# Seven to three tiles of lead for the row maxima in the last attention steps, with the chain of three blocks placed later

**Trace summary.** How to read it: one execution, slowest core, us unless ns; L and a number is a source line. 1 busy time by engine, 2 the same in 40 slices (tenths; PEclk the granted TensorE clock), 3 DMA queues, 4 the chain that set the end, 5 groups by cost and what they waited for, 6 DMA issues and landing times.

```text
span 578.4 us, 11528 instructions
## 1 busy us (share of the span) xinstructions
PE 542.9 (94%) x4071; PEld 261.4 (45%) x4071; DVE 525.7 (91%) x752; ACT 472.5 (82%) x829; POOL 155.0 (27%) x206
## 2 busy tenths in 40 slices
PE   4868999999999999999999999879899999999996
PEld 3333222222222222222222234358576888888884
DVE  7989899999999999999999977678876999999996
ACT  2540489999999999999999986848766999999995
POOL 3586104422457144423442342000000000000000
PEclk9978599999999999999999999999889999999999
DMA  6169421444235413443244170032146454454322
GB/s 208 48 187 318 82 81 40 104 112 103 54 70 112 112 58 57 111 112 83 46 99 112 58 239 1 6 118 91 27 106 219 138 155 145 137 154 148 102 80 73
DMA packets 52961, 62.25 MB, mean 108 GB/s; under 512 B 7276, under 2 KB 34684, under 8 KB 52904
## 3 DMA queue, kind: packets, MB, share of 16 engines
q1 hardware_dynamic: 50456, 58.37, 37.8%
q10 hardware_dynamic: 2448, 3.15, 1.5%
HBM read 45.46 MB, written 15.99 MB: 106 GB/s over the span
## 4 chain that ended last, share of the span: by engine, by line
PE 61%; DVE 22%; ACT 9%; issue 3%; DMA 2%; POOL 1%; SPq 1%; ACTq 0%; POOLq 0%; DVEq 0%
PE bank_o L1331 24%; PE bank_e L1313 13%; DVE g_sb L1211 11%; PE bank_m L1303 10%; ACT g_hi L917 6%; DVE g_lo L1219 6%; DVE neg_max L1035 2%; PE bank_o L1340 2%; ACT oT L845 1%; DMA cb<-comb_rows 1%; PE bank_m L1492 1%; PE bank_e L1505 1%; PE bank_e L1502 1%; PE bank_m L1494 1%; PE bank_e L1448 1%
## 5 line engine op out<-in xcount | busy, mean ns | idle before, releaser
L1035 DVE TENSOR_REDUCE neg_max<-bank_m 128x1 f32<-128x1024 f32 x256 | 295.4, 1219 | 8.0 <-PE bank_m L1303 4.5
L838 ACT ACTIVATE prob<-bank_e 128x512 f32<-128x512 f32 x480 | 259.0, 597 | 36.0 <-PE bank_e L1313 30.3
L1331 PE MATMUL bank_o<-prob,Vs 128*32 128x256 f32 (+1 forms) x1968 | 159.0, 401 | 0.9
L1303 PE MATMUL bank_m<-Ks,Qs 48*128 48x512 bf16 x512 | 133.9, 397 | 7.8 <-DMA Ks<-k_rows 3.9
L1313 PE MATMUL bank_e<-Qs,Ks 50*128 50x512 bf16 x480 | 128.2, 392 | 0.0
L1211 DVE TENSOR_TENSOR g_sb<-g_sb,cb 128x512 f32<-128x512 f32 x128 | 83.2, 691 | 14.3 <-ACT g_sb L908 7.2
L917 ACT CAST g_hi<-g_sb 128x512 fp32r<-128x512 f32 x128 | 78.4, 623 | 20.0 <-DVE g_sb L1211 14.0
L908 ACT ACTIVATE g_sb<-bank_m,bias 128x512 f32<-128x512 f32 x128 | 85.7, 688 | 6.1 <-PE bank_m L1494 6.0
L1219 DVE TENSOR_TENSOR g_lo<-g_sb,g_hi 128x512 fp32r<-128x512 f32 x128 | 83.1, 690 | 5.9 <-ACT g_hi L917 0.7
L1331 PEld LDWEIGHTS bank_o<-prob,Vs 128*32 128x32 f32 x1968 | 40.8, 108 | 97.8 <-ACT prob L838 81.2
L1313 PEld LDWEIGHTS bank_e<-Qs,Ks 50*128 50x128 bf16 x480 | 27.3, 94 | 101.4 <-ACT prob L838 99.6
(11 more groups left out here) (169 smaller groups left out, 512.2 us busy)
## 6 DMA issues: line engine op xcount, KB each, us to landing
cb<-comb_rows SPq DMA_DIRECT2D x64, 256.0 KB, 3.3
Qs<-q_rows SPq DMA_DIRECT2D x32, 192.0 KB, 4.0
Ks<-k_rows SPq DMA_DIRECT2D x31, 192.0 KB, 4.4
raw_w<-in_w SPq DMA_DIRECT2D x32, 128.0 KB, 2.6
high_rows<-high_w SPq DMA_DIRECT2D x16, 256.0 KB, 2.1
low_rows<-low_w SPq DMA_DIRECT2D x16, 256.0 KB, 2.7
w_hi<-high_rows SPq DMA_DIRECT2D x16, 256.0 KB, 2.7
w_lo<-low_rows SPq DMA_DIRECT2D x16, 256.0 KB, 2.9
```

The source lines that it names most:

```text
L838: act.activation(prob[:, at:at + wide, :], bank_e[:, bank * TB:(bank + wide) * TB].rearrange("p (a t) -> p a t", t=TB), ACT.Exp, scale=flo ...
L1035: dve.tensor_reduce(neg_max[q][:, r:r + 1], bank_m[r % 2][:, :], AX.X, ALU.max, negate=True).then_inc(max_ok, 1)
L1303: mm = pe.matmul(bank_m[r % 2][:, half * TB:(half + 1) * TB], Qs[q][rows, hh, t * P:(t + 1) * P], Ks[q][rows, hh, :], start=True, stop=True)
L1331: mm = pe.matmul(bank_o[hh * VW:(hh + 1) * VW, cols], Vs[p][:, half * (KT // 2) + at, hh, :], prob[:, (phase * UNITS + u) % RING, cols], s ...
```

**Timings so far.**

| what | value |
|---|---|
| time, median of 3 | 580.18 us |
| profiled execution, its own time | 580.22 us |
| span of its profile | 578.4 us |
| TensorE busy | 542.9 us (94%) |
| VectorE busy | 525.7 us (91%) |
| ScalarE busy | 472.5 us (82%) |
| GpSimd busy | 155.0 us (27%) |
| window 300 to 320 us (in the attention) | TensorE 19.78, VectorE 19.77, ScalarE 19.02 us busy |
| window 340 to 360 us (chain, start of the last step) | TensorE 19.11, VectorE 13.92, ScalarE 13.71 us busy |
| mean granted TensorE clock | 0.97 |

**Reference program.**

```python
h = _layernorm(x) * (1 + ca) + sa                      # x: (2, 1024, 128), 16 heads of 8
scores = einsum('bthd,bshd->bhts', rope(q), rope(k)) / sqrt(8)
attn = softmax(scores, axis=-1)                        # max, exp, sum: one row per query
out = einsum('bhts,bshd->bthd', attn, v).reshape(B, T, C)
x = x + ga * (out @ Wo.T + bo)
h = _layernorm(x) * (1 + cb) + sb
probs = softmax(h @ router_w + router_b)               # top 4 of 16 experts
x = x + gb * sum_e (gelu(h @ w1[e] + b1[e]) @ w2[e] + b2[e]) * combine[:, e]
```

**Modification.** The lead, seven tiles up to step 10, falls by one in each of the steps 11 to 14, to three. Steps 10 to 13 each compute 15 tiles in place of 16 (the one at score 31 falls away), step 14 computes 13 in place of 9, the last at score 25 in place of 17. The chain in step 14 moves from the scores 22, 23, 25, 26, 28 to the scores 27 to 31.

```diff
-CHAIN_IN = {22: (("turn", 0), ("turn", 1)), 23: (("turn", 2),), 25: (("out", 0),), 26: (("out", 1),), 28: (("out", 2),)}
+CHAIN_IN = {27: (("turn", 0), ("turn", 1)), 28: (("turn", 2),), 29: (("out", 0),), 30: (("out", 1),), 31: (("out", 2),)}
...
+def ahead(n):
+
+    return SKEW - max(0, min(4, n - (NSTEP - 6)))
...
             def dve_step(n, p, more=True):
-                for r in range(SKEW, MAXU):
+                for r in range(ahead(n), MAXU):
                     maxima(n + 1, (p + 1) % NBUF, r)
...
                 turn_shift(n + 1, (p + 1) % NBUF)
                 if more:
-                    for r in range(1, SKEW):
+                    for r in range(1, ahead(n + 1)):
                         maxima(n + 2, (p + 2) % NBUF, r)
...
-                tiles = [(n + 1, after, r) for r in range(SKEW, MAXU)]
+                tiles = [(n + 1, after, r) for r in range(ahead(n), MAXU)]
                 if not ending:
-                    tiles += [(n + 2, next_but_one, r) for r in range(SKEW)]
+                    tiles += [(n + 2, next_but_one, r) for r in range(ahead(n + 1))]
...
-                            if j == MAXU - SKEW:
+                            if j == MAXU - ahead(n):
                                 pe.wait_ge(staged[next_but_one], staged_count(n + 2))
```

**After the run.** Change in run time: +1.4%.

The change makes the kernel slower: 589.28 us, the median of 5 runs (587.73 to 590.10), against 579.64 us before (579.16 to 581.29), ratio 1.0144 with an interval of 1.0117 to 1.0172. The predicted range ended at 583.4 us.

The account below looks back on a forecast made before the run. The prediction took VectorE to bound the attention narrowly, with ScalarE close behind; 2.4 us lost in step 14 less 1.0 us gained in steps 10 to 13 made it 1.4 us slower: 581.6 us, between 579.6 and 583.4 us.

Parts of the forecast that it names:

- whether that of step 15 would be in time: Shift of step 15, last step of the attention: comes some 4.5 us later, but expected still in time.
- The gain of the four shorter steps: Steps 10 to 13, one reduction of 1.16 us fewer each: 0.25 us gained per step, about 1.0 us in all.
- VectorE sets the pace by a hair: Attention steps: VectorE's 16 gapless reductions (18.56 us) and transpose (0.20) make a step of about 18.8 us, ScalarE close behind.
- one distance of 18.57 us between two products: From score 20 of step 13 to score 20 of step 14, before: 18.57 us, the guide for the shorter steps' gain.
- The loss at the end of step 14: Step 14 from score 20 on, passed on to the last step: 2.4 us lost in all.
- as forecast (0.8): End of step 14: third output product stands behind score 31, exposing about 0.8 us of VectorE's sum x1.
- 0.5 was forecast: Step 14: the chain waits for the last reduction (1.16 us), of which about 0.5 us is not covered.
- The remaining terms, 0.6 and 0.5 us: Step 14: three more maxima tiles ahead of the chain, 0.6 us; chain work no longer overlapping with exponentials, 0.5 us.

**Why the prediction was wrong.**

**The main cause, a wait that the prediction put at nothing: the shift of the softmax came late for steps 13 and 14.** The prediction asked of the shift only whether that of step 15 would be in time, and counted no wait for steps 13 and 14, whose maxima slip as well. The last maximum of step 14 was done 5.1 us before the step's first score: 1.0 us until the transpose, with the split and a reduction of the step after in it, then 4.0 us for transpose, a store of 1.93 us, a load of 1.57 us. Before the change there was about one tile of time to spare. The change let the last tile of the next step slip from score 17 to scores 21 and 24 of the steps 12 and 13, and TensorE stood idle for 1.06 us and 2.20 us. With these waits taken away (the scores got the shift of a step earlier, all work left in place) steps 13 and 14 took 18.70 us each, and the stretch from step 11 to the end of the attention was 5.2 us shorter than with the change, of 7.7 us that it had lost. The ratio fell from 1.0144 to 1.0054. For step 15 the prediction was right: its first pair waits for the sum x1, not for the shift. The slack could be read from the trace of the kernel before, in SyncE's queue and in TensorE's timeline: the shift's store for step 13 was issued at 304.12 us, and the first score of that step stood at 309.33.

```profile
304.12 0.53 SPq L414 DMA_DIRECT2D shift_rows<-shift_T  x1
309.33 0.38 PE L1313 MATMUL bank_e<-Qs,Ks 50*128 50x512 bf16 x1
```

From the issue to the score it is 3.84 us where the score waits (step 13 with the change), so by this estimate the shift was there at 307.96 and 1.4 us were free. The change made the shift up to 3.7 us later.

**The clock, also missed: 1.35 us.** After the 2.2 us wait the granted clock was 0.66 and 0.50 in the next two stretches of 2 us. With the same wait filled by nine matmuls it stayed at 1.00, and the step was 1.35 us shorter, in the one execution traced. The wait of 2.20 us and 1.35 us of clock are 3.55 of the 3.88 us that the step lost. What lowers the clock, and after how long an idle time, is not shown: filling the wait of 2.2 us kept it up here, and waits of nearly one length had both outcomes (last section).

**The gain of the four shorter steps, predicted 1.0 us, was about 0.1.** A second step that failed reads: "VectorE sets the pace by a hair", with 0.25 us of gain for each of four steps. One reduction of 1.16 us less left the step at 18.79 us (step 11 to 12), and the three stretches from step 11 to 14 together at 56.26 us where no score waited for its shift, against 56.35 before. VectorE was 3.0 us less busy in them and the steps kept their length, so by this TensorE and ScalarE need some 18.7 us a step without it; which of the two holds the step is not shown. The prediction took as its guide one distance of 18.57 us between two products, with one tile fewer (that of score 19) right at its end; over whole steps the gain was not repeated.

**The loss at the end of step 14, predicted 2.4 us, was right: 2.19 us there and 0.43 in the last step.** With the chain moved and the lead left at seven it was 1.13 and 0.42, with TensorE idle for 0.88 us ahead of the first pair of the last step until the sum x1, as forecast (0.8). The other 1.1 us come with the four extra maxima: TensorE stood idle for 0.47 us until the last reduction, where 0.5 was forecast, and began the chain at 349.88 us. The remaining terms, 0.6 and 0.5 us, were not measured one by one. Two extra maxima, with the chain at its old place, made this end 1.25 us longer.

The sum: 1.21 + 3.88 + 2.19 + 0.43 = 7.7 us in the traces. The medians differ by 9.6 and the ratio makes it 8.3 us. The cause of the surplus is open; the part behind the attention is from 200.95 to 205.24 us long in the six profiled executions, which is enough to hold it.

**What to carry to other kernels.**

Work that runs ahead of its use has a deadline: the start of its use less the whole trip from the last piece to the first reader. Here two small dependent transfers (1.93 and 1.57 us) make most of that trip of 5.1 us, and one reduction of other work that stands in the queue ahead of the transpose belongs to it too. Before lowering a lead, work out the slack at every step that it touches, not only at the last; it is read from two rows, the issue of the transfer and the first reader. Down to this slack (here one tile of seven) a lower lead made no step wait for over 0.3 us, and each tile below it cost 1.1 us, about a full tile of time, plus 1.35 us of clock where TensorE idled for 2.2 us. The work taken from one step lands in another, and has its price there: with the lead lowered only to six and five in the last two steps, the two more maxima in step 14 made its end 1.25 us longer.

An engine that is busy without a gap is not for that reason the one that sets the pace. Here three engines were within 4% of each other (TensorE 55.83, VectorE 55.80, ScalarE 53.63 us busy from 276.0 to 332.5 us, before), and a reduction of 1.16 us less for one of them in each of three steps gave 0.09 us in all.

**What the runs showed of the hardware.**

After an idle time of TensorE of 2.20 us (start of step 14, with the change) its granted clock was 0.66 from 332 to 334 us and 0.50 from 334 to 336 us, while after one of 1.06 us (start of step 13) it did not fall, as the windows of the change from 312 to 316 us show (it is the third number from the right in the rows of windows):

```profile
312.00:316.00 4.00, 3.83 (x38) 1.28 (x36) 3.90 (x4) 3.88 (x8) 1.29 (x2) 1.00 1.04 189
```

Idle times of nearly one length had both outcomes. At the start of the experts' stage TensorE waits for `g_hi` in all six profiled executions, 2.23 to 2.29 us. In four of them the clock fell (lowest stretch of 2 us behind the wait: 0.56 before, 0.51 with the change, 0.50 where the shift was not waited for, 0.50 where the wait was filled), and in two it stayed at 1.00 (the chain alone moved, the lead at five). In the kernel before, after a wait of 2.26 us, the granted clock fell:

```profile
407.40 0.50 PE L1502 MATMUL bank_e<-g_hi,w_hi 128*128 128x512 f32 x1 [2.26 <-ACT g_hi L917]
```

```profile
408.00:410.00 2.00, 2.00 (x6) 1.49 (x6) 1.86 (x16) 1.12 (x2) 0.00 (x0) 0.56 0.57 123
410.00:412.00 2.00, 2.00 (x7) 1.46 (x5) 1.90 (x6) 0.50 (x1) 0.00 (x0) 0.59 0.06 16
```

With the chain alone moved, the same wait was 2.29 us long and the clock stayed:

```profile
409.61 0.50 PE L1502 MATMUL bank_e<-g_hi,w_hi 128*128 128x512 f32 x1 [2.29 <-ACT g_hi L917]
```

```profile
410.00:412.00 2.00, 2.00 (x9) 1.41 (x8) 1.90 (x15) 1.33 (x3) 0.00 (x0) 1.00 0.51 118
412.00:414.00 2.00, 0.89 (x4) 0.39 (x3) 1.86 (x7) 0.29 (x1) 0.00 (x0) 1.00 0.09 22
```

The stage behind the attention was 203.17 us long in the first execution and 200.95 us in the second. Up to the last 5 us of the span, its clock fell twice with the kernel before (from 408 and from some 428 us, to 0.56 and 0.50) and with the change (to 0.51 and 0.50), once where the shift was not waited for (to 0.50), never with the chain alone moved or the lead at five, and three times where the wait was filled (to 0.50, 0.56 and 0.50); the stage took 203.17, 203.47, 201.47, 200.95, 201.54 and 205.24 us. The mean granted clock says that this holds beyond the traces: it was 0.970 in 16 of 22 executions of the kernel before and 0.976 in 8 of 10 with the chain alone moved. That the clock makes the difference was not tested by itself, but the lengths go with it, and a gain there of about 2 us can hide the 1.55 us lost in the attention.

The store of 8 KB and the load behind it, both issued by SyncE, took 1.93 and 1.57 us on their way at the start of step 14 and 1.92 and 1.58 us at that of step 13, with the change, and 1.93 and 1.72 us at that of step 14 where the wait was filled. How this time splits is not shown by any run here.
